# Expert slots as pairs of 128-row halves: 36 slots that may hold two experts each, in place of 39 slots of one expert

**Profiler page.** One profiled execution on the slowest core, in us unless ns is written; L12 is line 12 of the kernel. 1 busy time (PEld: TensorE's weight loads), 2 busy tenths in 40 slices (PEclk: granted clock), 3 DMA queues, 4 the chain that ended last, 5 costly groups with the idle time before them and its releaser, 6 DMA issues. The chain is left out here.

```text
span 1270.5 us, 33165 instructions
## 1 busy us (share of the span) xinstructions
PE 1043.7 (82%) x11660; PEld 769.8 (61%) x11660; DVE 972.2 (77%) x2544; ACT 706.3 (56%) x1327; POOL 841.4 (66%) x984
## 2 busy tenths in 40 slices
PE   3653998479998999898989897489993989999697
PEld 1432876246666767676766665378882765666466
DVE  7872876577889998989899985488875956778672
ACT  4821655346667777677776666236662644444173
POOL 5773777325777788888888889626773316888751
PEclk9985999789999999999999999589996998999999
DMA  8113431221111111111111110333323000000001
GB/s 270 47 49 103 113 108 59 93 56 40 40 41 40 41 45 49 49 48 39 45 47 45 41 40 22 97 100 96 105 67 119 33 2 1 1 1 1 1 26 42
DMA packets 92560, 71.72 MB, mean 56 GB/s; under 512 B 39408, under 2 KB 81808, under 8 KB 91760
## 3 DMA queue, kind: packets, MB, share of 16 engines
q1 hardware_dynamic: 82960, 48.58, 14.5%
q0 software_dynamic: 9440, 21.02, 4.9%
HBM read 30.19 MB, written 24.17 MB: 43 GB/s over the span
## 5 line engine op out<-in xcount | busy, mean ns | idle before, releaser
L1912 ACT ACTIVATE diff_prob<-diff_st_ps 128x512 f32<-128x512 f32 x384 | 225.6, 599 | 135.7 <-PE diff_st_ps L2361 133.7
L2057 DVE TENSOR_REDUCE diff_peak<-diff_s_ps 128x2 f16<-128x512 f32 (+1 forms) x384 | 256.0, 682 | 42.3 <-PE diff_s_ps L2336 22.8
L1839 POOL TENSOR_SCALAR_AFFINE_SELECT diff_prob<-diff_prob 128x256 f32<-128x256 f32 (+1 forms) x384 | 184.0, 492 | 98.6 <-ACT diff_prob L1912 95.6
L433 POOL DMA_INDIRECT exp_ys<-moe_y_sb,moe_dest x156 | 152.8, 979 | 88.7 <-ACT moe_y_sb L516 44.8
L2361 PE MATMUL diff_st_ps<-diff_qT,diff_k_one 128*128 128x256 f16 (+1 forms) x1024 | 147.5, 248 | 2.4 <-DMA diff_qT<-diff_peakT 2.4
L2384 PE MATMUL diff_ot_ps<-diff_prob,diff_v 128*32 128x128 f32 x3072 | 125.0, 281 | 10.0 <-POOL diff_prob L1839 7.8
L509 ACT ACTIVATE moe_h_hi<-moe_h 128x512 f16<-128x512 f32 x94 | 59.2, 630 | 87.3 <-DVE moe_h L741 87.3
L2384 PEld LDWEIGHTS diff_ot_ps<-diff_prob,diff_v 128*32 128x32 f32 x3072 | 73.1, 110 | 45.0 <-issue 22.7
L2336 PE MATMUL diff_s_ps<-diff_k_one,diff_qT 128*128 128x256 f16 x512 | 99.0, 275 | 0.0
L1805 POOL TENSOR_TENSOR diff_rms<-diff_ms,all_neghalf 128x16 f32<-128x16 f32 x32 | 93.5, 2921 | 6.1 <-DVE diff_ms L2081 5.5
L2694 POOL TENSOR_TENSOR lin_y<-lin_state,lin_qT 128x512 f32<-128x512 f32 x64 | 81.1, 1267 | 15.5 <-DVE lin_state L2842 12.8
(11 more groups left out here) (399 smaller groups left out, 3018.3 us busy)
## 6 DMA issues: line engine op xcount, KB each, us to landing
moe_xg<-exp_xs SPq DMA_DIRECT2D x78, 130.0 KB
diff_k_one<-diff_kT SPq DMA_DIRECT2D x128, 64.0 KB, 2.0
diff_qT<-diff_peakT SPq DMA_DIRECT2D x256, 1.0 KB
diff_yg<-exp_ys SPq DMA_DIRECT2D x14, 256.0 KB, 2.9
fetched_yg<-exp_ys SPq DMA_DIRECT2D x7, 512.0 KB, 4.0
diff_k_tri<-diff_kT SPq DMA_DIRECT2D x64, 50.0 KB
diff_q_tri<-diff_qT SPq DMA_DIRECT2D x64, 50.0 KB
exp_ys<-moe_y_sb,moe_dest POOLq DMA_INDIRECT x156
```

Source lines behind the costliest of these rows:

```text
L433: nc.gpsimd.indirect_dma_start(out=ew.ys, out_offset=bass.IndirectOffsetOnAxis(ap=dest[:, s, j:j + 1], axis=0), in_=y_sb[:, s % YR, j], in ...
L1839: nc.gpsimd.affine_select(out=pr, in_=pr, compare_op=ALU.is_ge, fill=0.0, base=0, pattern=[[0, n], [1, P]], channel_multiplier=-1).then_in ...
L1912: nc.scalar.activation(prob[:, u % RING], st_ps[:, u % 2], ACT.Exp, scale=SCALE).then_inc(exp_ready, 1)
L2057: nc.vector.tensor_reduce(to, s_ps[:, u % 2].rearrange("p (m k) -> p m k", m=n), op=ALU.max, axis=AX.X, negate=True).then_inc(max_ready, 1)
```

**Starting point.**

- time, median of 3 runs: 1272.55 us (1270.96 to 1272.65)
- profiled execution, its own time: 1272.26 us
- its span, first to last instruction: 1270.5 us
- mean granted TensorE clock: 0.938
- TensorE matmul (PE) busy: 1043.7 us (82%), 11660 instructions
- TensorE weight load (PEld) busy: 769.8 us (61%)
- VectorE (DVE) busy: 972.2 us (77%)
- GpSimd (POOL) busy: 841.4 us (66%)
- ScalarE (ACT) busy: 706.3 us (56%)

**Task.**

```
D, H, E, K, S = (128, 256, 8, 2, 1)
shared_out = (silu(xf @ sw1) * (xf @ sw3)) @ sw2
logits = xf @ router_w.T + experts_bias
rw, sel = top_k(logits, K);  rw = softmax(rw)
cw = (one_hot(sel, E) * rw[..., None]).sum(axis=1)
g, u = einsum('td,edh->teh', xf, w1), einsum('td,edh->teh', xf, w3)
moe_out = einsum('te,teh,ehd->td', cw, silu(g) * u, w2)

x = x + 0.5 * moe(layernorm(x));  x = x + diff_attention(layernorm(x))
x = x + 0.5 * moe(layernorm(x));  x = x + 0.5 * quantized_ffn(layernorm(x))
x = x + linear_attention(layernorm(x));  # then a second quantized_ffn
```

**Modification.** Rows are placed in blocks of 128, "halves". The tables hold 72 halves, each with a first row and an expert, and a slot is any two consecutive halves, which may belong to different experts. An expert's rows are rounded up to 128 in place of 256, and 36 slots replace 39. The fetch of a slot becomes two DMAs of 128 rows, the read of the expert table two reads, the destinations are computed half by half, and the up products are made per half, with the weights of that half's expert: 24 matmuls of 128 columns where there were 12 of 256. The down products were already made per half; each now addresses the weights of its own expert.

```diff
-REGION = 4096 + 256
-PAD = 16
-SLOT = 256
-SLOTS = 39
+REGION = 4096 + P
+PAD = 8
+SLOT = 2 * P
+SLOTS = 36
+HALVES = 2 * SLOTS
...
             def fetch_rows(s):
-                row = sp.value_load(row_tab[0:1, s:s + 1], min_val=0, max_val=E * REGION + P * PAD - SLOT)
+                top_row = E * REGION + P * PAD - P
+                rows_at = [sp.value_load(row_tab[0:1, J * s + j:J * s + j + 1], min_val=0, max_val=top_row) for j in range(J)]
                 if s >= XR:
                     sp.wait_ge(gT_in_psum, s - XR + 1)
                     sp.wait_ge(dest_ready, s - XR + 1)
-                sp.dma_start(xg[:, s % XR], ew.xs[bass.ds(row, SLOT)].rearrange("(j p) d -> p j d", p=P)).then_inc(row_in[s % XR], 16)
+                for j in range(J):
+                    sp.dma_start(xg[:, s % XR, j], ew.xs[bass.ds(rows_at[j], P)]).then_inc(row_in[s % XR], 16)
...
             def make_tables():
-                slot_no = ew.slot_row[:].unsqueeze(2).broadcast_to([P, SLOTS, E])
+                half_no = ew.half_row[:].unsqueeze(2).broadcast_to([P, HALVES, E])
...
-                step(nc.vector.tensor_tensor(passed[:], slot_no, upto[:].unsqueeze(1).broadcast_to([P, SLOTS, E]), ALU.is_ge))
+                step(nc.vector.tensor_tensor(passed[:], half_no, upto[:].unsqueeze(1).broadcast_to([P, HALVES, E]), ALU.is_ge))
...
                 words = xg[:, s % XR, :, 2 * P:].bitcast(F32)
-                step(nc.vector.scalar_tensor_tensor(place[:, s % 2], words[:, :, 0], own_region[:, s:s + 1], words[:, :, 1],
-                                                    ALU.not_equal, ALU.add))
+                for j in range(J):
+                    n = J * s + j
+                    last = nc.vector.scalar_tensor_tensor(place[:, s % 2, j:j + 1], words[:, j, 0:1], own_region[:, n:n + 1], words[:, j, 1:2],
+                                                          ALU.not_equal, ALU.add)
+                step(last)
...
             def transpose_rows(s):
-                pe.wait_ge(row_in[s % XR], 16 * (s // XR + 1))
+                pe.wait_ge(row_in[s % XR], 16 * J * (s // XR + 1))
...
             def expert_of(s):
-                experts[s] = pe.value_load(expert_tab[0:1, s:s + 1], min_val=0, max_val=E)
+                experts[s] = [pe.value_load(expert_tab[0:1, J * s + j:J * s + j + 1], min_val=0, max_val=E) for j in range(J)]
 
             def expert_up(s):
-                e = experts[s]
+                of = experts[s]
...
-                        for n, (wt, part) in enumerate(((ew.up_hi, 0), (ew.up_hi, 1), (ew.up_lo, 0))):
-                            lhs = wt[:, bass.ds(e, 1), which, c * P:(c + 1) * P].rearrange("p a b -> p (a b)")
-                            last = nc.tensor.matmul(ps[:, i % 2, c * SLOT:(c + 1) * SLOT], lhs, xgT[:, s % 2, part],
-                                                    start=(n == 0), stop=(n == 2))
+                        for j, e in enumerate(of):
+                            out = ps[:, i % 2, c * SLOT + j * P:c * SLOT + (j + 1) * P]
+                            for n, (wt, part) in enumerate(((ew.up_hi, 0), (ew.up_hi, 1), (ew.up_lo, 0))):
+                                lhs = wt[:, bass.ds(e, 1), which, c * P:(c + 1) * P].rearrange("p a b -> p (a b)")
+                                last = nc.tensor.matmul(out, lhs, xgT[:, s % 2, part, j * P:(j + 1) * P], start=(n == 0), stop=(n == 2))
                     last.then_inc(done, 1)
                     if which == 0 and s + 1 < SLOTS:
                         expert_of(s + 1)
...
             def expert_down(s):
-                e = experts.pop(s)
+                of = experts.pop(s)
                 i = at["slot", s]
                 pe.wait_ge(lo_ready, i + 1)
                 bank_read(i)
-                for j in range(J):
+                for j, e in enumerate(of):
```

More of the change, by code:

```diff
@@ L129, in __init__ @@
         self.region = nm.sb("region", [P, E], F32)
-        self.slot_row = nm.sb("slot_row", [P, SLOTS], F32)
+        self.half_row = nm.sb("half_row", [P, HALVES], F32)
         self.pad_of = nm.sb("pad_of", [P, E + 3], F32)
@@ L157, in load_consts @@
         sp.dma_start(self.region[:], w["region"].broadcast_to([P, E])).then_inc(self.consts_in, 16)
-        sp.dma_start(self.slot_row[:], w["slot_row"].broadcast_to([P, SLOTS])).then_inc(self.consts_in, 16)
+        sp.dma_start(self.half_row[:], w["half_row"].broadcast_to([P, HALVES])).then_inc(self.consts_in, 16)
         sp.dma_start(self.pad_of[:], w["pad_of"]).then_inc(self.consts_in, 16)
@@ L256, in sorted_moe @@
         n_of = nm.sb("n_of", [P, E], F32)
-        filled = nm.sb("filled", [P, E, NT * P // SLOT], F32)
+        filled = nm.sb("filled", [P, E, NT], F32)
         slots_of = nm.sb("slots_of", [P, E], F32)
@@ L268, in sorted_moe @@
         pad_rows = nm.sb("pad_rows", [P, 2], I32)
[L269 to L274, removed]
+        passed = nm.sb("passed", [P, HALVES, E], F32)
+        moved = nm.sb("moved", [P, HALVES, E], F32)
+        slot_at = nm.sb("slot_at", [P, HALVES], F32)
+        row_tab = nm.sb("row_tab", [P, HALVES], I32)
+        expert_tab = nm.sb("expert_tab", [P, HALVES], I32)
+        own_region = nm.sb("own_region", [P, HALVES], F32)
         place = nm.sb("place", [P, 2, J], F32)
@@ L633, in make_tables @@
             def make_tables():
-                slot_no = ew.slot_row[:].unsqueeze(2).broadcast_to([P, SLOTS, E])
+                half_no = ew.half_row[:].unsqueeze(2).broadcast_to([P, HALVES, E])
                 step(nc.vector.tensor_tensor(n_of[:], run[:], ew.region[:], ALU.subtract))
-                nslots = NT * P // SLOT
-                step(nc.vector.tensor_tensor(filled[:], n_of[:].unsqueeze(2).broadcast_to([P, E, nslots]),
-                                             ew.slot_row[:, 0:nslots].unsqueeze(1).broadcast_to([P, E, nslots]), ALU.is_gt))
+                step(nc.vector.tensor_tensor(filled[:], n_of[:].unsqueeze(2).broadcast_to([P, E, NT]),
+                                             ew.half_row[:, 0:NT].unsqueeze(1).broadcast_to([P, E, NT]), ALU.is_gt))
                 step(nc.vector.tensor_reduce(slots_of[:], filled[:], op=ALU.add, axis=AX.X))
-                step(nc.vector.tensor_scalar(slots_of[:], slots_of[:], float(SLOT), None, ALU.mult))
+                step(nc.vector.tensor_scalar(slots_of[:], slots_of[:], float(P), None, ALU.mult))
                 nc.vector.tensor_scalar(jump[:], slots_of[:], -1.0, float(REGION), ALU.mult, ALU.add)
                 step(nc.vector.tensor_tensor_scan(upto[:], all_one[:], slots_of[:], 0.0, ALU.mult, ALU.add))
-                step(nc.vector.tensor_tensor(passed[:], slot_no, upto[:].unsqueeze(1).broadcast_to([P, SLOTS, E]), ALU.is_ge))
+                step(nc.vector.tensor_tensor(passed[:], half_no, upto[:].unsqueeze(1).broadcast_to([P, HALVES, E]), ALU.is_ge))
                 with nc.allow_low_precision(reason="whole numbers below 2**24"):
                     nc.vector.tensor_reduce(expert_tab[:], passed[:], op=ALU.add, axis=AX.X)
-                step(nc.vector.tensor_tensor(moved[:], passed[:], jump[:].unsqueeze(1).broadcast_to([P, SLOTS, E]), ALU.mult))
+                step(nc.vector.tensor_tensor(moved[:], passed[:], jump[:].unsqueeze(1).broadcast_to([P, HALVES, E]), ALU.mult))
                 step(nc.vector.tensor_reduce(slot_at[:], moved[:], op=ALU.add, axis=AX.X))
-                step(nc.vector.tensor_tensor(slot_at[:], slot_at[:], ew.slot_row[:], ALU.add))
+                step(nc.vector.tensor_tensor(slot_at[:], slot_at[:], ew.half_row[:], ALU.add))
                 step(nc.vector.tensor_scalar(own_region[:], expert_tab[:], float(REGION), None, ALU.mult))
@@ L3044, in layout @@
     d["region"] = (np.arange(E, dtype=np.float32) * REGION).reshape(1, -1)
-    d["slot_row"] = (np.arange(SLOTS, dtype=np.float32) * SLOT).reshape(1, -1)
+    d["half_row"] = (np.arange(HALVES, dtype=np.float32) * P).reshape(1, -1)
     p = np.arange(P)
     T = d["x"].shape[0] * d["x"].shape[1]
-    d["pad_of"] = np.concatenate([p[:, None] // PAD == np.arange(E), p[:, None] % PAD,
+    each = P // E
+    d["pad_of"] = np.concatenate([p[:, None] // each == np.arange(E), p[:, None] % each,
                                   E * REGION + P * PAD + p[:, None], np.full((P, 1), NO_TOKEN)], axis=1).astype(np.float32)
```

**Outcome.** Change in run time: +10.3%.

| | before | after |
|---|---|---|
| median, 8 runs each | 1271.94 us | 1403.28 us |
| lowest to highest | 1270.45 to 1272.77 | 1400.21 to 1404.39 |
| ratio | | 1.1032, 95% interval 1.102 to 1.1044 |
| span of the profiled execution | 1270.5 us | 1401.4 us |
| PE matmul busy | 1043.7 us (82%) | 1099.9 us (78%) |

A forecast was written before the change was run, and what follows sets the result against it. TensorE and GpSimd shared one pace, 2.53 us a slot; TensorE's queue would then bound it. Adding 0.5 and 0.3 us gave 3.3, taken as 3.25 for overlap: 72 slots against 197 us, 37 more, 1310 us, range 1286 to 1332.

The forecast's parts named there:

- the array's work stays: Up products on TensorE: 24 of 128 columns for 12 of 256 leave about 2.2 us of array work a slot.
- a second read adds 0.5 us a slot: TensorE's queue: a second expert-table read holds it 0.302 + 0.151 us with nothing to hide it, so 0.5 us added.
- twelve more address operations add 0.3 us a slot: TensorE's queue: 46 ns operations and companions double from 12 to 24; shorter matmuls hide them less, 0.3 us added.
- GpSimd then waits for TensorE: Sending of slot results: TensorE at an estimated 3.3 us a slot sets the pace; GpSimd's sends take 2.52 us.
- tables, fetches and the extra VectorE operation stay hidden: Per slot: tables, twice as many half-size fetches and one more small VectorE operation add no time.
- The sum: Both stages: 72 slots at 3.25 us against about 197 us for 78 slots, 37 us more, 1310 us.
- The strongest case for the other side: TensorE's queue: read and addresses overlap array work, GpSimd keeps the pace at 2.52 us, giving 1257 us; faster had chance 0.10.
- wholly exposed queue work: TensorE's queue: case with none of the added queue work overlapped, 3.5 us a slot, giving 1328 us.

**Why the prediction was wrong.**

It said 1310 us, within 1286 to 1332; the kernel took 1403.28 us against 1271.94. The direction was right, the size was not: 131 us more, where 37 were forecast.

The main cause of the slowdown is TensorE's own instruction queue. The change gives each of the 72 slots a second expert, and with it a second read of the expert table and a second set of address operations, and the array waits for them. With constant experts, so without reads and address operations and with everything else as changed, the kernel took 1265.1 us, 138 us less. Single runs, where the kernel before moved by 4 us from run to run, split the loss in three steps that add up: a second, unused read put into the kernel before gave 1318.8 us (46.9 more); the changed kernel with both reads but one expert for both halves gave 1307.3 us (11.5 less, the balance of six fewer slots and of all else that changed but the addresses: halved fetches, destinations half by half, narrower products); giving each half its own addresses leads to 1403.3 us (96.0 more). The granted clock is not the cause: of two neighbouring slots of the changed kernel, one at a mean granted clock of 0.66 took 4.55 us and one at 1.00 took 4.72 us.

Step by step:

- That the array's work stays, since products of 128 columns start 0.055 us apart: right. The kernel before with its up products split into two of 128 columns took 1272.7 us beside 1273.4.
- That a second read adds 0.5 us a slot, since nothing hides it: right in kind and a little low. Put into the kernel before it cost 46.9 us over 78 slots, 0.60 us each; taken out of the changed kernel it gave 41.7 us over 72, 0.58 us each. It occupies the queue for 0.645 us, of which the profile shows 0.47 us as execution; the prediction had summed two of the shown parts, 0.302 and 0.151 us.
- That twelve more address operations add 0.3 us a slot: this is the step that failed. They measured 96.0 us over 72 slots, 1.33 us each, more than four times that. The 0.3 us was less than even their bare durations (six pairs of 46 and 32 ns are 0.47 us), as if the queue kept most of its lead, the distance by which it runs ahead of the array. In the changed kernel's trace an operation of 46 ns starts 0.095 us before the weight load behind it, and one of 32 ns 0.06 us before its own, so three products of 128 columns come every 0.24 us instead of 0.17. Against the run with one expert for both halves, by medians over slots at the full granted clock, that and the small waits around it take 0.25 us in transposes and g, 0.48 in u and the step behind it, and 0.22 in the down products. And once the queue is never ahead, the first read hides nothing: it starts 0.05 us after the last weight load of g instead of 0.46 us before, another 0.48 us.
- That GpSimd then waits for TensorE: right. It waits 2.4 us in a slot for the copy of the results, and 209.9 us in all, where it waited 44.8 us.
- That tables, fetches and the extra VectorE operation stay hidden: right to within about 8 us. Without the queue's work the changed kernel gained 7 us on the kernel before instead of the 15 that six slots of 2.53 us are worth. The profile shows its first send 3.8 us later, behind a second fetch that was waited for 3.1 us, and sends that start on average 1.311 and 1.324 us apart in the two layers instead of 1.277 and 1.306, 3.7 us in all. What sets the sends apart was not isolated.
- The sum. 72 slots of the measured 4.63 us, less 78 of 2.52, is 137 us, near the 131 measured; the prediction's 3.25 us a slot gave 37.

The strongest case for the other side, that the reads and addresses are issued while the array works off its queue, held only for the old count: before, the read started 0.34 us ahead of the last weight load of g. Nor was the range wide enough: it took "wholly exposed queue work" as 3.5 us a slot, but the changed slot takes 4.6 us, and at the full granted clock the queue's work is what fills it.

**What to carry to other kernels.**

When weights are chosen by a register, count TensorE's queue as an engine of its own: per block, add the distances between starts (not the shown durations) of reads, address operations and products, and compare the sum with the array's time. As long as the queue is ahead its work is free, but the operation that uses up the lead exposes all that stood behind it, so pricing each one by its shown duration came out too low here. A coarser unit that shares one read and one set of addresses among more columns can be worth its padding: here 0.6 us for a read and 1.3 us for addresses in each of 36 slots stood against 3 slots of 2.5 us saved in 39.

**What the runs showed of the hardware.**

- A register read from SBUF on TensorE's queue showed 0.302, 0.151 and 0.018 us of execution and took 0.645 us from start to start.
- Products of 128 columns, each with a weight load of its own, kept starting 0.056 us apart at the granted full clock over a run of twelve, and splitting 256-column products into them cost nothing (1272.7 beside 1273.4 us). The Trainium skill, "TensorE: Matmul & The Clock Gate", section "Back-to-back issue gap", gives about 81 ns for each matmul of 128 columns in a stream of weight loads and matmuls; here the measurement decides.
- A pair of address operations for every three such products turned 0.17 us into 0.24 us. Why the pair costs 0.155 us of distance where its execution is 0.078 us no run separates.
- A slower array gives the queue its lead back: in a slot of the changed kernel at a mean granted clock of 0.66 the first read started 0.40 us before the last weight load of g, at 1.00 0.05 us after it, and the slots took 4.55 and 4.74 us.
